# A two-layer graph kernel: ordered zeros, 40 held chunks, and bulk loads that follow landed scatters

**Profile.** The page is one execution under the profiler, slowest core; times in us unless marked ns, Lnnn a source line. Parts: engine busy times, 40 slices in busy tenths (PEclk is TensorE's granted clock), DMA queues, the critical chain, the costliest instruction groups (busy, mean ns, idle before and its releaser), DMA issues. The chain is left out here.

```text
span 3109.2 us, 50683 instructions
## 1 busy us (share of the span) xinstructions
PE 1557.5 (50%) x14858; PEld 1234.1 (40%) x14858; DVE 1974.9 (64%) x5367; ACT 933.9 (30%) x2650; POOL 2343.5 (75%) x1623
## 2 busy tenths in 40 slices
PE   2143333333233333332248887888888787888100
PEld 2143333333222223232236665666655565656100
DVE  3154444444788888886737777776666676677775
ACT  0000000000233333332324444444444444444332
POOL 0578888888888878878867787877777777776644
PEclk8555555555565655565569889998888888888655
DMA  9868888744999999999956666667667766776698
GB/s 390 280 155 197 193 186 186 179 80 63 231 267 266 270 277 275 270 277 289 245 160 188 187 187 187 188 194 205 194 192 205 205 194 191 205 200 179 207 373 319
DMA packets 539721, 678.83 MB, mean 218 GB/s; under 512 B 193822, under 2 KB 410030, under 8 KB 527178
## 3 DMA queue, kind: packets, MB, share of 16 engines
q1 hardware_dynamic: 339196, 524.26, 51.0%
q0 software_dynamic: 187680, 102.54, 23.7%
q10 hardware_dynamic: 12802, 51.56, 4.1%
HBM read 357.34 MB, written 320.85 MB: 218 GB/s over the span
## 5 line engine op out<-in xcount | busy, mean ns | idle before, releaser
L517 POOL DMA_INDIRECT acc<-pay,targets x391 | 628.7, 1608 | 181.4 <-issue 133.6
L553 POOL DMA_INDIRECT edge_rows<-table,gidx x391 | 388.8, 994 | 125.8 <-issue 113.4
L517 POOL DMA_INDIRECT table<-pay,targets x263 | 409.1, 1555 | 90.2 <-issue 84.1
L517 POOL DMA_INDIRECT table<-held,targetd x263 | 409.2, 1556 | 80.6 <-issue 71.8
L815 PE MATMUL pair<-parts,sames 128*128 128x64 bf16 x5856 | 271.9, 216 | 322.3 <-issue 224.7
L815 PEld LDWEIGHTS pair<-parts,sames 128*128 128x128 bf16 x5856 | 251.9, 114 | 356.7 <-issue 342.4
L806 PE MATMUL pair<-ident,cols 128*128 128x128 f32 x391 | 108.1, 431 | 569.8 <-ACT cols L606 569.8
L869 PE MATMUL pair<-xaT,w 128*128 128x512 f32 x588 | 374.5, 724 | 0.7 <-ACT xaT L667 0.7
L879 PE MATMUL pair<-w2c,hT 128*128 128x64 f32 x2350 | 341.4, 296 | 1.6 <-ACT hT L675 1.6
L879 PEld LDWEIGHTS pair<-w2c,hT 128*128 128x128 f32 x2350 | 334.6, 220 | 3.5 <-ACT hT L675 2.5
L806 PEld LDWEIGHTS pair<-ident,cols 128*128 128x128 f32 x391 | 69.5, 216 | 583.6 <-ACT cols L606 455.1
(11 more groups left out here) (116 smaller groups left out, 3491.1 us busy)
## 6 DMA issues: line engine op xcount, KB each, us to landing
node_rows<-table SPq DMA_DIRECT2D x97, 1280.0 KB
table<-node_rows SPq DMA_DIRECT2D x97, 768.0 KB
table<-held SPq DMA_DIRECT2D x24, 2112.0 KB, 8.2
same_kept<-sames SPq DMA_DIRECT2D x97, 320.0 KB
sames<-same_kept SPq DMA_DIRECT2D x97, 320.0 KB
early_s<-held ACTq DMA_DIRECT2D x1, 25344.0 KB, 75.3
acc<-held SPq DMA_DIRECT2D x22, 1152.0 KB
node_rows<-in_x SPq DMA_DIRECT2D x97, 256.0 KB, 2.8
```

What stands on the lines that cost most here:

```text
L517: nc.gpsimd.indirect_dma_start(dest[:, :], bass.IndirectOffsetOnAxis(ap=target[c][off % 4][:, g:g + 1], axis=0), pay[c][off % 4][:, g * F: ...
L553: nc.gpsimd.indirect_dma_start(xg[off % 4][0:n, g * ROW:(g + 1) * ROW], None, table[:, :], bass.IndirectOffsetOnAxis(ap=gidx[off % 4][0:n, ...
```

**Starting point.**

| what | value |
|---|---|
| median of three runs | 3113.6 us (3111.46 to 3120.51) |
| profiled execution, its span | 3110.95 us, 3109.2 us |
| GpSimd, VectorE, TensorE, ScalarE busy | 75%, 64%, 50%, 30% |
| 0 to 78 us | 388 GB/s, DMA share 0.97 |
| 1640 to 2160 us, 2160 to 2890 us | 190 and 194 GB/s, GpSimd busy 411.92 and 556.50 us |
| 2905 to 3109 us | 332 GB/s, DMA share 0.91 |

**Task.**

```python
# x: 100000 x 64, src, dst: 50000, edge_attr: 50000 x 64, all float32
agg = zeros(100000, 64).at[src].add(edge_attr).at[dst].add(edge_attr)
h = relu(concatenate([x, agg], axis=1) @ W1 + b1)            # 128 hidden
x1 = layernorm(x + h @ W2 + b2)
q, k, v = (einsum('nhf,hfg->nhg', x1.reshape(n, 4, 16), W) for W in (Wq, Wk, Wv))
alpha = (q[dst] * k[dst]).sum(-1) / sqrt(16) * (edge_weight_n2 * edge_weight)[:, None]
msg = alpha[:, :, None] * v[dst]
out = layernorm(x1 + segment_sum(msg, src, n).reshape(n, 64))
```

**Modification.** SyncE waits for the first early table's zeros before it issues the first piece of the second's. `HELD` goes from 32 to 40; three tables that only stage one needs (`earlier`, `ew`, `ew2`) become views of `held`, and `node_out` is halved, so that stage three's eight row buffers are all views of `node_rows`. In stage two SyncE waits, ahead of the loads and the store of step i, until `landed` has counted i - 4 steps. The loops of stage three run eight steps unrolled three times, of which the first 20 steps use held chunks.

```diff
-HELD = 32
+HELD = 40
...
+    MIXED = (HELD // 2 + 7) // 8 * 8
...
-        node_out = sb("node_out", [P, 4 * JL * F])
+        node_out = sb("node_out", [P, 4 * JF])
...
-        to_spare = [held[:, ZW + c * (TL + 1):ZW + (c + 1) * (TL + 1)] for c in (0, 1)]
+        to_spare = views(held[:, ZW:], 2, TL + 1)
+        ew, ew2 = views(held[:, ZW + 2 * (TL + 1):], 2, TL + 1)
+        earlier = held[:, ZW + 4 * (TL + 1):ZW + 4 * (TL + 1) + G * P]
...
-        rows_l = views(node_rows, 6, JL * F) + views(node_out, 2, JL * F)
+        rows_l = views(node_rows, 8, JL * F)
...
             for n in range(SHARED):
 
+                if n == 0:
+                    sp.wait_ge(S["early_s_zeroed"], 16)
                 clear_early_d(2 * n)
...
-            def nodes_step(i, off, stores=True):
+            def nodes_step(i, off, stores=True, gated=True):
+
+                if gated:
+                    sp.wait_ge(chain[2]["landed"], at(i, off + 2 - LAG)[0])
...
             for n in range(8):
-                nodes_step(0, n)
+                nodes_step(0, n, gated=False)
...
             for k in range(SB // 4 * 4, SB + BEHIND + 5):
-                nodes_step(0, k)
+                nodes_step(0, k, gated=False)
...
-            for n in range(8):
-                load_last(0, n, kept=True)
-            with sp.Fori(1, HELD // 16) as i:
-                for n in range(8):
-                    load_last(i, n, kept=True)
-            with sp.Fori(HELD // 16, CH // 8) as i:
+            for f in range(MIXED):
+                load_last(0, f, kept=f < HELD // 2)
+            with sp.Fori(MIXED // 8, CH // 8) as i:
...
-                before = HELD // 16
+                before = (HELD // 2 + 7 - s) // 8
```

More of the change, by code:

```diff
@@ L59, in build @@
     JF, CH = J * F, SB // 2
-    assert SB % 4 == 1 and BEHIND == 4 and HELD % 16 == 0
+    MIXED = (HELD // 2 + 7) // 8 * 8
+    assert SB % 4 == 1 and BEHIND == 4 and HELD % 4 == 0
     ROW = 5 * F
@@ L151, in build @@
         ident = sb("ident", [P, P])
-        earlier = sb("earlier", [P, G * P])
         w1 = sb("w1", [2 * F, HID])
@@ L171, in build @@
         spare_f = sb("spare_f", [P, G])
-        ew = sb("ew", [P, TL + 1])
-        ew2 = sb("ew2", [P, TL + 1])
         weight = sb("weight", [P, TL + 1])
@@ L195, in build @@
         pay = [slots_of(sb, "pay", [P, G * F], slots=4), quads[3:7]]
-        assert ZW + 2 * (TL + 1) <= HELD * JF - 7 * G * F
+        assert ZW + 4 * (TL + 1) + G * P <= HELD * JF - 7 * G * F
         xg, nin = views(edge_rows, 4, G * ROW), views(node_rows, 4, J * ROW)
@@ L1261, in last_step @@
                 invert_last(i, off - 2)
[L1263 to L1268, removed]
+            for f in range(MIXED):
+                last_step(0, f, kept=f < HELD // 2)
+            with dve.Fori(MIXED // 8, CH // 8) as i:
                 for n in range(8):
```

**Predicted.** The prediction took GpSimd's issue of scatters and gathers to pace the middle stage. Gains of 39 us there, 6 in the last stage and 5 at the start sum to 50, so 3064 us, between 3035 and 3103.

**After the run.** About level: a run takes 0.42% less time than it did.

The changed kernel takes 3099.87 us (median of nine runs, 3094.39 to 3104.39), the kernel before 3112.6 us beside it (nine runs, 3102.79 to 3120.51). The ratio is 0.9958, 95% interval 0.9946 to 0.9969: 13 us faster, where 50 us were forecast. The profiled execution took 3094.39 us, its span is 3092.6 us, against 3109.2 us before.

What follows compares the result with a forecast made beforehand.

Steps and rivals of the forecast that it cites:

- What paces the middle stage: Middle stage, about 1577 to 2900 us: GpSimd issues four scatters and four gathers per step back to back; VectorE waits for gathers.
- The step that failed: Middle stage: gate moves loads about 9 us later; 50 later steps lose 0.6 us each, 44 earlier 0.2: about 39 us.
- The forecast's rival: Middle stage: gated node rows reach VectorE late, 97 steps grow 0.5 us each, giving 3151 us; slower had chance 0.08.
- 40 chunks held: Last stage: keeping 8 more chunks removes 2.1 MB of loads at 332 GB/s, saving 6 us.
- The zeros' order: Start: first scatter no longer shares engines with 2.9 MB of second table's zeros; 7 us back, about 5 left after waits.

**Why the prediction failed.**

The forecast was 3064 us, 50 us faster, in a range of 3035 to 3103. The kernel takes 3099.87 us, 13 us faster: the direction is right and the time lies near the range's slow end, but three quarters of the gain did not come. The gain that came is that of the other two parts, the zeros' order and the 40 chunks: with the gate left out the kernel was 15.6 us faster than the kernel before.

**What paces the middle stage: right.** GpSimd issues four scatters and four gathers a step, and what it idles beyond 0.30 us between them is what can be won. When the bulk loads went out once gathers had landed, that idle vanished and a step fell from 13.5 to 12.66 us.

**The step that failed: the gate moves the bulk loads "to the moment the earlier scatters have landed. They then run beside scatters that nobody yet waits for".** 39 of the 50 us hung on it, and the gate (SyncE's wait on the count `landed` ahead of its bulk loads) brought none: put alone into the kernel before it gave 3107.28 us against 3106.61, a ratio of 1.0002 (0.9985 to 1.0019), and the changed kernel has a ratio of 0.995 (0.993 to 0.997) without it and of 0.9958 (0.9946 to 0.9969) with it. The moment came nearly as foreseen: a node load went out 8.9 us (median) ahead of the next step's first scatter before the change, and 0.56 us ahead of it with the gate. What was left out is what is in flight at that moment: not scatters alone, but the step's gathers, for which VectorE does wait. All 88 gated loads went out between a step's first gather and VectorE's use of its rows; before, none did. In part the count also rises early. GpSimd's sequencer reaches the increment while gathers that precede it in the program are still to be carried out: in 33 of 88 steps at least one of them had not begun. The Trainium skill, "Advanced Engine Details and Errata", section "Sequencer and Instruction Queues", says that the sequencer pushes an engine instruction into a queue, where it waits for semaphores and resources, and that other engine instructions can be read and queued while ucode executes; the third gather of a step that starts at 2303.68, behind the increment of 2303.46 that follows it in the program, agrees.

**Main cause of the outcome: the gathers pay for the bulk loads in place of the scatters.** 1.6 MB of loads, and the store, sent out among the gathers delay these: VectorE begins with their rows 3.87 us after the last gather's issue on average in place of 2.04, and over 5 us after it in 32 of 90 steps. That delay is on the path: VectorE starts late, the index copy for a later gather is late, GpSimd stalls for it. From 2160 to 2880 us the waits for landed scatters fell from 34.5 to 4.0 us, GpSimd's idle time before scatters only from 109.3 to 101.0. The proof is the kernel that differs in the gate's condition alone: gated on the gathers having landed it took 3046.79 us, a ratio of 0.9799 (0.9774 to 0.9824) to the kernel before, so 60 us faster in place of 13, with rows 1.98 us after the last gather. Its loads go out about 2.5 us later than with the count, and the middle stage is 1272.5 us in place of 1319.4; with the loads there it is 51 us shorter than in the kernel before, where 39 were forecast. The Trainium skill, "DMA: Bandwidth & Descriptors", section "Issuing engines are not separate DMA queues", says that transfers started by SyncE, ScalarE or GpSimd run on the same 16 engines and interleave; rows that come 2.0 us after the last gather where the node load went out 8 us ahead of it, and 5.7 us after it where the load went out 2.5 us ahead, agree.

**The forecast's rival was nearer in kind.** It named as the way to a slower kernel that the gate would tie node rows to GpSimd's progress and VectorE would wait for them, 0.5 us a step. What came late were edge rows, not node rows: from 1800 to 2880 us no wait of VectorE for a node load stands among the waits of the changed kernel.

**40 chunks held: about right in size.** The last stage was forecast 6 us shorter for 2.1 MB less at 332 GB/s, and is 4.9 us shorter, 202.7 in place of 207.6; the two other traces with 40 chunks have 202.1 and 205.5, the two others with 32 have 207.4 and 207.7. The two parts other than the gate bring 15.6 us together when the gate is left out, the zeros' order alone 7; the rest, some 8 us, is the difference and was not run by itself.

**The zeros' order: right in size, the way there only in part.** Forecast were 7 us won at the first scatter and about 2 lost among the zeros. 7.1 were won. By the end of the shared steps 4.3 us of them were left in the trace of the order alone, but only 1.3 to 1.7 in the three traces of kernels whose tables also lie in `held`; why is not shown. The runs of the order alone give 7 us, with an interval of 2 to 11, so that the forecast 5 lie in it shows little.

**What to carry to other kernels.**

Where small transfers on the critical path share engines with bulk ones, look at the phase: find the part of a step in which nothing in flight is waited for, and let the bulk start be released by the landing that ends the sensitive part (here the gathers), not by a count that another engine raises in passing. An increment made by an engine's own instruction stream told here that the stream got there, not that the engine had finished what stands ahead of it (33 of 88 steps), nor that its transfers had landed; check in the trace when the released transfer goes out, and list all that is in flight then. When waits of one kind go down and the step stays as long, look for the wait that took their place, in the chain.

**What was not expected of the hardware.**

- GpSimd's semaphore increment ran ahead of two indirect transfers that it stands behind in program order: in the changed kernel it is recorded at 2303.46, the load that it releases goes out at 2303.75, and the gathers of 2303.68 and 2304.93 begin only behind it. In 8 of 88 steps it was two gathers, in 25 one, in 55 none.
- Idle time put down to "issue" held waits too: in the changed kernel it is 1.27 us before the scatter at 2320.33, and the index copy at 2319.03 is what GpSimd's order waits for there. The 0.30 us of an unhindered gap is the measure to subtract.
- Two traces of the same first-stage code, of the kernel before and of that with the gate alone, differ by 5.6 us (1410.4 and 1404.8 us from the shared steps to the first gather), so a part of a stage can't be judged from one pair of traces at that size.
